# Norms taken into feed-forward, time mixing and channel mixing: three unrolled batch pipelines for nine separate stages

**Profile.** The page is one execution under the profiler, slowest core; times in us unless marked ns, Lnnn a source line. Parts: engine busy times, 40 slices in busy tenths (PEclk is TensorE's granted clock), DMA queues, the critical chain, the costliest instruction groups (busy, mean ns, idle before and its releaser), DMA issues. The chain is left out here.

```text
span 4349.4 us, 84799 instructions
## 1 busy us (share of the span) xinstructions
PE 3323.9 (76%) x26708; PEld 2561.5 (59%) x26708; DVE 2678.6 (62%) x6232; ACT 2060.3 (47%) x6499; POOL 1509.6 (35%) x1299
## 2 busy tenths in 40 slices
PE   3599999999999999999994835987254347429885
PEld 1378777777777787777782614765122235227663
DVE  5477877877787788777774546321289855463220
ACT  2477767776777777677753221322042132303221
POOL 0133323333233333333320002888424400007887
PEclk9799999999999999999996956989666669659887
DMA  1322322232223223222321040222300000122223
GB/s 49 87 75 65 76 73 68 66 82 68 66 66 79 72 65 76 75 66 68 83 50 44 0 127 15 40 41 41 59 3 0 0 6 0 42 85 39 41 41 37
DMA packets 512786, 232.48 MB, mean 53 GB/s; under 512 B 217857, under 2 KB 488193, under 8 KB 512386
## 3 DMA queue, kind: packets, MB, share of 16 engines
q1 hardware_dynamic: 467042, 193.72, 17.4%
q0 software_dynamic: 45056, 33.59, 5.6%
q10 hardware_dynamic: 288, 0.13, 0.0%
HBM read 149.51 MB, written 77.86 MB: 52 GB/s over the span
## 5 line engine op out<-in xcount | busy, mean ns | idle before, releaser
L894 POOL TENSOR_TENSOR gd_delta_d<-gd_delta,gd_end_decay 128x512 f32<-128x512 f32 x128 | 187.1, 1483 | 959.1 <-DVE gd_delta L1011 959.1
L626 PE MATMUL gd_W<-gd_w_all,gd_ht 128*128 128x512 f32 x512 | 272.2, 657 | 40.0 <-POOL gd_ht L882 19.4
L914 POOL TENSOR_TENSOR gd_v_s<-gd_v_s,gd_minus_root_k 128x512 f32<-128x512 f32 x128 | 130.4, 1040 | 347.7 <-DVE gd_minus_root_k L961 347.7
L945 DVE TENSOR_TENSOR_SCAN gd_decay<-gd_alpha,gd_four_ident 128x512 f32<-128x512 f32 x128 | 248.3, 1941 | 4.1 <-PEq L685 4.1
L626 PE MATMUL gd_Y<-gd_w_all,gd_ht 128*128 128x512 f32 x512 | 243.3, 598 | 1.6 <-ACT gd_v_s L777 1.6
L1478 POOL DMA_INDIRECT out_x<-moe2x_made,moe2x_token x128 | 210.6, 1645 | 40.7 <-issue 38.1
L1478 POOL DMA_INDIRECT moe_acc<-moex_made,moex_token x128 | 210.3, 1643 | 40.7 <-issue 38.1
L817 ACT ACTIVATE gd_sq_o<-gd_o 128x128 f32<-128x128 f32 x512 | 151.8, 297 | 111.5 <-DVE gd_o L1028 86.5
L1617 DVE TENSOR_TENSOR moe2x_biased<-moe2x_down,moe_b_all 128x512 f32<-128x512 f32 x32 | 22.1, 692 | 293.0 <-PE moe2x_down L1536 293.0
L1617 DVE TENSOR_TENSOR moex_biased<-moex_down,moe_b_all 128x512 f32<-128x512 f32 x32 | 22.1, 692 | 289.5 <-PE moex_down L1536 289.5
L618 PE MATMUL gd_Y<-gd_k_t 128*128 128x128 f32 x1024 | 146.0, 302 | 60.6 <-ACT gd_k_t L777 60.6
(11 more groups left out here) (435 smaller groups left out, 9632.0 us busy)
## 6 DMA issues: line engine op xcount, KB each, us to landing
gd_alpha<-alpha_dram SPq DMA_DIRECT2D x64, 512.0 KB, 3.7
neg_dram<-gd_neg_lt SPq DMA_DIRECT2D x128, 256.0 KB, 3.1
gd_inv<-inv_dram SPq DMA_DIRECT2D x64, 512.0 KB, 4.2
gd_inv_t<-inv_dram SPq DMA_DIRECT2D x64, 512.0 KB, 5.4
inv_dram<-gd_base_w SPq DMA_DIRECT2D x128, 64.0 KB, 2.6
moe_rows<-nm_stage SPq DMA_DIRECT2D x32, 256.0 KB, 2.3
gd_base_a<-neg_dram SPq DMA_DIRECT2D x64, 64.0 KB, 2.7
moe_acc<-m_X SPq DMA_DIRECT2D x1, 4096.0 KB
```

Of the source, the lines that this page charges most:

```text
L626: nc.tensor.matmul(bank[bank_of(name, g)][:, :], ht[:, :], w_all[:, n, g * 512:(g + 1) * 512], start=True, stop=True).then_inc(filled[bank ...
L894: tt(delta_d[g][:, :, :], delta[g][:, :, :], bc(end_decay[c % 2][:, g, :], P), ALU.mult).then_inc(made["delta_decayed"], 1)
L914: tt(v[:, :, :], v[:, :, :], bc(minus_root_k[:, g, :], P), ALU.mult).then_inc(made["v_scaled"], 1)
L945: nc.vector.tensor_tensor_scan(flat(decay[g]), alpha[:, g * 512:(g + 1) * 512], flat(four_ident), 0.0, ALU.mult, ALU.add).then_inc(made["s ...
```

**Old kernel.**

| what | value |
|---|---|
| time, median of 3 runs (lowest to highest) | 4345.29 us (4345.23 to 4357.82) |
| time of the profiled execution, its span | 4351.15 us, 4349.4 us |
| busy share of the span: TensorE, VectorE, ScalarE, GpSimd | 76%, 62%, 47%, 35% |

**Reference program.**

```python
ln(x)  = (x - mean(x)) / sqrt(var(x) + 1e-5)
rms(x) = x / sqrt(mean(x*x) + 1e-6)

# block a, its end: a = rms-normed delta-rule attention added to ln(x)
x = x + (a + square(relu(rms(a) @ W_fc)) @ W_proj)
# experts: 8 experts, each takes its top 2048 tokens
x = x + moe(ln(x))
# block b
n  = ln(x)
h  = ln(n) * ln1_g + ln1_b;  hx = shifted by one token
k, v, r = (mix of h and hx) @ wk, wv, wr;  r = sigmoid(r)
n  = n + (r * wkv_scan(k, v)) @ wo      # running maximum and two running sums over the tokens
h  = ln(n) * ln2_g + ln2_b;  hx = shifted by one token
kk = square(relu((mix of h and hx) @ cwk))
rr = sigmoid((mix of h and hx) @ cwr)
x = x + (n + rr * (kk @ cwv))
# experts again
x = x + moe(ln(x))
```

**Modification.** The separate norm stages, the second load of x and the copy back are gone from these places. Three functions are written out over the batches, each engine's tasks in a fixed order per step, with the batch that each task works on given as an offset to the step. Most buffers are doubled. In time mixing `a_keep`, `a_new` and `f_keep * num` go from VectorE to GpSimd, and the scaling into `M.X1` from VectorE to ScalarE. The expert layers stay as they are, but for the copy back.

```diff
 def build(nc, I, out):
-        load_phase(nc, M, I, "reload")
-        norm_phase(nc, M, "nf", M.X1, 1e-6, rms=True)
-        ffn_phase(nc, M, I, "ffa", I["W_fc"], I["W_proj"])
...
-        norm_phase(nc, M, "nm", M.X, 1e-5, rows=rows)
-        moe_phase(nc, M, I, "moe", rows, acc, M.X)
-        rwkv_phase(nc, M, I)
-        norm_phase(nc, M, "nm2", M.X, 1e-5, rows=rows)
+        ffn_fused_phase(nc, M, I, rows)
+        moe_phase(nc, M, I, "moe", rows, acc)
+        rwkv_phase(nc, M, I, acc, rows)
 def rwkv_phase(nc, M, I, source, rows):
-        norm_phase(nc, M, "n1", M.X, 1e-5, eps2=1e-5, keep=M.X1, affine=(V("ln1_g"), V("ln1_b")))
-        rwkv_mix_phase(nc, M, I, V)
-        norm_phase(nc, M, "n2", M.X1, 1e-5, affine=(V("ln2_g"), V("ln2_b")))
-        rwkv_channel_phase(nc, M, I, V)
+        rwkv_mix_phase(nc, M, I, V, source)
+        rwkv_channel_phase(nc, M, I, V, rows)

+def ffn_fused_phase(nc, M, I, rows):
+        def run(s0, *tasks):
+            for task, ahead in tasks:
+                if 0 <= s0 + ahead < B:
+                    task(s0 + ahead)
+        STEPS = range(-3, B + 4)
+        # sync: x in 4 pieces; after each batch's g_staged the rows go to DRAM
+        # gpsimd
+                run(n, (sum_x, 1), (square_last, 0))
+        # tensor
+                run(n, (lift, 0), (turn_in, 1), (turn_out, -3), (lower, -1))
+        # scalar
+            def squares(b):
+                for j in range(TPB):
+                    last = nc.scalar.activation(sq_f[:, j, :], M.X1[:, b * TPB + j, :], ACT.Square, accum_out=sum_f[b % 2][:, j:j + 1])
...
+                run(n, (clip(0), 0), (squares, 3), (clip(1), 0), (root, -2), (clip(2), 0), (scale_f, 2), (clip(3), 0), (copy_ht, 1),
+                    (scale_g, -2), (keep, -3))
+        # vector
+                run(n, (add, -2), (measure, -2), (unit_of_f, 3), (square(0), 0), (unit_of_g, -2), (square(1), 0), (square(2), 0))

 def rwkv_mix_phase(nc, M, I, V, source):
+        STEPS = range(-4, B + 2)
+        # sync: the accumulator in 4 pieces into M.X
+        # vector, ahead of the steps: bn_stats of all 64 tiles, scales and shifts of both norms
+        # tensor
+                run(n, (project, 2), (turn_in, 3), (output, -1))
+        # scalar
+                run(n, (scale, 4), (take_k, 2), (keep, 3), (first_exps, 1), (take_v, 2), (take_h, 3), (second_exps, 1), (take_r, 2))
+        # gpsimd
+            def arguments(b):
...
+                tt(a_keep[p][:, :], peak[p][:, 0:S], peak[p][:, 1:], ALU.subtract)
+                tt(a_new[p][:, :], ks[p][:, :], peak[p][:, 1:], ALU.subtract).then_inc(a_ready, 1)
...
+            def part_of_fa(b):
...
+                tt(fa[p][:, :], f_keep[p][:, :], num[:, 0:S], ALU.mult).then_inc(fa_part, 1)
+                run(n, (output, -1), (with_v, 0), (arguments, 1), (part_of_fa, 0))
+        # vector
+                run(n, (maxima, 1), (sums, 0), (add, -1))

 def rwkv_channel_phase(nc, M, I, V, rows):
+        F_AHEAD, G_BEHIND = 4, 2
+        # tensor
+                run(n, (lift, 0), (receive, 0), (turn_in, 2), (turn_out, -3), (lower, -1))
+        # gpsimd
+                run(n, (differ, 1), (square(POOL_F[0]), 0), (square(POOL_F[1]), 0), (sum_x, 0))
+        # scalar: roots takes both norms' roots (Sqrt), open_r the gate (Sigmoid)
+                run(n, (clip(0), 0), (clip(1), 0))
+                if measures(n):
+                    roots(n)
+                run(n, (clip(2), 0), (clip(3), 0), (scale_f, F_AHEAD), (scale_g, -G_BEHIND), (take_h, 2), (open_r, 0))
+        # vector: measure takes bn_stats of M.X1 four batches ahead and of M.X two behind, units the reciprocals
+                run(n, (add, -2))
+                if measures(n):
+                    measure(n)
+                run(n, (square(DVE_F[0]), 0))
+                if measures(n):
+                    units(n)
+                run(n, (mix, 1), (square(DVE_F[1]), 0), (keep, -3))
```

More of the change, by code:

```diff
@@ new lines, in _, with sum_x, square_last @@
+            to = rows.rearrange("(b t p) d -> b p t d", p=P, t=TPB)
+            for b in range(B):
+                sp.wait_ge(g_staged, b + 1)
+                sp.dma_start(to[b], stage_g[b % 2][:, :, :]).then_inc(rows_out[b % 2], 16)
+            for p in range(2):
+                sp.wait_ge(rows_out[p], 16 * (B // 2))
+        @block.gpsimd
+        def _(pool):
+            def sum_x(b):
+                pool.wait_ge(x_in[b * PIECES // B], 16)
+                nc.gpsimd.tensor_tensor(M.X[:, ts(b), :], M.X[:, ts(b), :], M.X1[:, ts(b), :], ALU.add).then_inc(summed, 1)
+            def square_last(b):
+                f = NF - 1
+                pool.wait_ge(relu_done, NF * b + f + 1)
+                if b >= 2:
+                    pool.wait_ge(down_done, b - 1)
+                nc.gpsimd.tensor_tensor(hid[b % 2][:, f, :], relu[:, f, :], relu[:, f, :], ALU.mult).then_inc(last_squared, 1)
+            for n in STEPS:
+                run(n, (sum_x, 1), (square_last, 0))
@@ new lines, in turn_out, with lower @@
+            def turn_out(b):
+                pe.wait_ge(g_staged, b + 1)
+                if b:
+                    pe.wait_ge(kept, b)
+                for j in range(TPB):
+                    last = nc.tensor.transpose(turn_g[:, j * P:(j + 1) * P], stage_g[b % 2][:, j, :], M.ident[:, :])
+                last.then_inc(g_turned, 1)
+            def lower(b):
+                pe.wait_ge(squared, (NF - 1) * (b + 1))
+                pe.wait_ge(last_squared, b + 1)
+                if b >= 2:
+                    pe.wait_ge(added, b - 1)
@@ new lines, in clip, with task, root @@
+            def clip(f):
+                def task(b):
+                    act.wait_ge(up_done, NF * b + f + 1)
+                    if b:
+                        if f < NF - 1:
+                            act.wait_ge(squared, (NF - 1) * (b - 1) + f + 1)
+                        else:
+                            act.wait_ge(last_squared, b)
+                    nc.scalar.activation(relu[:, f, :], up[f][:, :], ACT.Relu).then_inc(relu_done, 1)
+                return task
+            def root(b):
+                act.wait_ge(g_var, b + 1)
+                if b >= 2:
+                    act.wait_ge(g_scaled, b - 1)
+                nc.scalar.activation(root_g[b % 2][:, :], var[b % 2][:, :], ACT.Sqrt, bias=eps_g[:, :]).then_inc(g_rooted, 1)
@@ L1207, in _, with link, add @@
-            in_pairs(dve, square, add)
+            tt, ts1 = nc.vector.tensor_tensor, nc.vector.tensor_scalar
+            links = [0]
+            def link(ins):
+                ins.then_inc(chain, 1)
+                links[0] += 1
+                dve.wait_ge(chain, links[0])
+            def add(b):
+                dve.wait_ge(down_done, b + 1)
+                dve.wait_ge(summed, b + 1)
+                x = M.X[:, ts(b), :]
+                tt(flat(x), down[b % 2][:, :], flat(x), ALU.add).then_inc(added, 1)
@@ new lines, in measure @@
+            def measure(b):
+                p = b % 2
+                dve.wait_ge(added, b + 1)
+                for j in range(TPB):
+                    last = nc.vector.bn_stats(stats[p][:, j, :], M.X[:, b * TPB + j, :])
+                link(last)
+                even, odd = stats[p][:, :, 0:3], stats[p][:, :, 3:6]
+                if b >= 2:
+                    dve.wait_ge(g_rooted, b - 1)
+                tt(mean[p][:, :], even[:, :, 1], odd[:, :, 1], ALU.add)
+                link(tt(tmp[p][:, :], even[:, :, 1], odd[:, :, 1], ALU.subtract))
+                tt(var[p][:, :], even[:, :, 2], odd[:, :, 2], ALU.add)
+                link(tt(tmp[p][:, :], tmp[p][:, :], tmp[p][:, :], ALU.mult))
+                ts1(mean[p][:, :], mean[p][:, :], 0.5, None, ALU.mult)
+                link(ts1(var[p][:, :], var[p][:, :], 1.0 / D, None, ALU.mult))
+                nc.vector.scalar_tensor_tensor(var[p][:, :], tmp[p][:, :], 0.25, var[p][:, :], ALU.mult, ALU.add).then_inc(g_var, 1)
@@ L1211, with moe_phase @@
 PARTS = 5
-def moe_phase(nc, M, I, tag, rows, acc, back=None):
+def moe_phase(nc, M, I, tag, rows, acc):
     with Space(nc, tag) as g:
@@ L1683, in _, with run @@
+        PIECES = 4
+        x_in = [s.sem(f"x_in{n}") for n in range(PIECES)]
+        block = s.block()
+        ts = lambda b: slice(b * TPB, (b + 1) * TPB)
+        STEPS = range(-4, B + 2)
+        def run(n, *tasks):
+            for task, ahead in tasks:
+                if 0 <= n + ahead < B:
+                    task(n + ahead)
         @block.sync
         def _(sp):
+            size = NT // PIECES
+            x = source.rearrange("(t p) d -> p t d", p=P)
+            for n in range(PIECES):
+                sp.dma_start(M.X[:, n * size:(n + 1) * size, :], x[:, n * size:(n + 1) * size, :]).then_inc(x_in[n], 16)
@@ L1742, in _, with scale, keep @@
-            in_pairs(act, take, exponentials)
+            def scale(b):
+                if b >= 2:
+                    act.wait_ge(turned, b - 1)
+                for j in range(TPB):
```

(194 more changed lines are left out.)

570 lines of the change are left out of this document (332 added, 238 removed).

**After the run.** The kernel now needs 6.4% less time.

The changed kernel took 4081.64 us in the median of 4 runs (4066.46 to 4083.74), against 4349.91 us for the kernel before (median of 4 runs, 4345.23 to 4357.82). The ratio on record is 0.9362, with an interval of 0.9346 to 0.9377; the two medians divided give 0.938. The profiled execution took 4083.74 us and has a span of 4082.0 us, 267.4 less than that of before.

The account below looks back on a forecast made before the run. The prediction took 930 us of replaced stages to lie wholly on the path and each new pipeline to be paced by its fullest engine. Pipelines of 185 + 325 + 219 = 729 us save 201: 4,145 us, range 4,085 to 4,210.

Parts of the forecast that it names:

- each pipeline is paced by its fullest engine: All three pipelines: operations of norms, reload and copy back join the batches, each pipeline paced by its fullest engine.
- The steps of about 10 us in feed-forward and 11.5 in channel mixing, and the time for fill and drain: Feed-forward: 160 us of steps plus 25, 185 for 252; channel mixing: 184 plus 35, 219 for 296.
- Time mixing, 17 us a step: Time mixing: three operations go from VectorE to GpSimd, step 17 us for 18.8; stage with vectors' load 325 for 382.
- The table loads of channel mixing as part of its step: Channel mixing: Sqrt and Sigmoid alternate on ScalarE, each costing a 1.28 us table load, within ScalarE's 9.5 us per batch.
- The sum: Replaced stages: 185 + 325 + 219 = 729 us for 930, so 201 us less.
- The way to the other side, steps whose work adds up instead of overlapping: Three pipelines: waits between engines chain steps to 16, 24, 17 us, about 1,020; kernel 4,435 us; slower given 0.03.

**Why the prediction was right in its direction and too small.**

The forecast was 4,145 us, 201 less than before, and the kernel took 4081.6, 268 less. The main cause of the measured outcome is that the work of five norms and most of a reload now runs beside the matmuls and scans of other batches, instead of before and after them. 930 us of stages that ran one after the other became 650 of three pipelines, 281 less, and each pipeline is not much longer than its fullest engine is busy. The old stages with their loops merely written out took 4309.5 us: straight code gives 45 us of the 268. The new feed-forward with all offsets between batches set to 0, the same instructions and the same merged stage, took 382.5 us for 144.8, worse than the 251.8 of the separate stages, and the kernel 4308 us. So for feed-forward, 107 of the 281 us, two runs show that it is the overlap. For time mixing and channel mixing the first of these runs excludes straight code, but no run took their offsets away, and none put back the work that channel mixing gave to GpSimd; there the overlap is read from the traces.

**That each pipeline is paced by its fullest engine: right for two of the three.** In the steady stretch of feed-forward TensorE is busy 78.8 of 78.8 us, in time mixing VectorE 184.1 of 185.6. In channel mixing the step is TensorE's own 9.0 us and a wait of 0.85 for the gate that ScalarE makes. VectorE is busy 9.6 us of that step, the most of all, and the forecast had no sum for it there.

**The steps of about 10 us in feed-forward and 11.5 in channel mixing, and the time for fill and drain: here the prediction failed.** The engines' sums behind the steps were 8.2 and 8.5 us (TensorE, ScalarE) in feed-forward, and about 10 in channel mixing. To both 1.5 us a step were added without a reason given, in effect an allowance for waits between engines, and 25 and 35 us for fill and drain (the first and last steps, in which not all engines have work). The trace has 7.88 and 9.86 us a step, and 19 us for the rest in either stage (144.8 less 16 times 7.88; 176.6 less 16 times 9.86). Feed-forward came out 40 us shorter than forecast (144.8 for 185), channel mixing 42 (176.6 for 219). Of these 82 us, 34 are the allowance: in its steady stretch feed-forward's TensorE never waits, and channel mixing's waits 0.85 us a step for 1.5. Fill and drain make 22. The engines' own sums, too dear by 0.6 and 1.0 us a step, make 26: in feed-forward ScalarE is busy 7.2 us a step for the 8.5 forecast, and TensorE's 7.88 for 8.2 is the step.

**Time mixing, 17 us a step: right in size, in part by luck, and wrong in what makes it up.** It takes 16.87 us, from 18.28, and 320.3 us with the vectors for 325 forecast. The forecast gave VectorE 13.5 busy us per batch after three operations left it, and GpSimd 12, said that the two stretch each other, and took 17 without a sum for it. They are 16.7 and 14.0: VectorE's sum, 16.5 before, did not fall at all. Three of its operations in the kernel before (start, length, operation):

```profile
3322.27 0.69 DVE L1815 TENSOR_TENSOR tm_fb<-tm_f_keep,tm_den 128x512 f32<-128x512 f32 x1 [0.19 <-DVE tm_num L1811]
3322.99 0.69 DVE L1816 TENSOR_TENSOR tm_fb<-tm_fb,tm_f_new 128x512 f32<-128x512 f32 x1
3323.72 0.69 DVE L1819 SCALAR_TENSOR_TENSOR tm_fb<-tm_r,tm_fb 128x512 f32<-128x512 f32 x1
```

And its timeline for one batch of the changed kernel:

```profile
3117.78 1.92 DVE L2013 TENSOR_TENSOR_SCAN tm_peak<-tm_decay_row,tm_k 128x512 f32<-128x512 f32 x1
3119.73 1.57 DVE L2015 SCALAR_TENSOR_TENSOR tm_top<-tm_k,rw_vec,tm_peak 128x512 f32<-128x512 f32 x1
3121.23 2.28 DVE L2020 TENSOR_TENSOR_SCAN tm_den<-tm_e_keep,tm_e_new 128x512 f32<-128x512 f32 x1
3123.43 1.99 DVE L2024 TENSOR_TENSOR_SCAN tm_num<-tm_e_keep,tm_ev 128x512 f32<-128x512 f32 x1
3125.34 1.51 DVE L2029 TENSOR_TENSOR tm_fb<-tm_f_keep,tm_den 128x512 f32<-128x512 f32 x1
3126.89 1.64 DVE L2030 TENSOR_TENSOR tm_fb<-tm_fb,tm_f_new 128x512 f32<-128x512 f32 x1
3128.56 1.64 DVE L2032 SCALAR_TENSOR_TENSOR tm_fb<-tm_r,tm_fb 128x512 f32<-128x512 f32 x1
3130.24 3.35 DVE L2034 RECIPROCAL tm_inverse<-tm_fb 128x512 f32<-128x512 f32 x1
```

The three `tm_fb` operations took 0.69 us each before, when GpSimd was idle beside them, and take 1.5 to 1.6 now, when its longer list has it at work there; the reciprocal, with one input, takes 3.35 us as ever. With the three moved operations put back on VectorE alone the step is 17.38 us and the kernel 4081.2 us, the same time within the measurement. With only the loops of the old stages written out the step is 18.08 us. So of the 1.41 us that a step became shorter, 0.2 are straight code, 0.7 the new order of the tasks with its doubled buffers, which took VectorE to 99% busy, and 0.5 the move. The Trainium skill, SBUF — State Buffer, section "Who interferes with whom", states that a VectorE instruction with two inputs in SBUF contends with a GpSimd instruction that reads SBUF. The trace agrees: 0.69 us became 1.5 to 1.6 for operations with two inputs, and 3.35 stayed 3.35 for the one with a single input.

**The table loads of channel mixing as part of its step: right that they are there, too dear.** They are 33 of 1.28 us, 42 us of ScalarE's time. With the roots taken by the other table's function, so that none is left in the steps, channel mixing took 168.6 us for 176.6: 8 us. The rest was hidden beside TensorE and VectorE, each busy 98% of a steady stretch without the loads.

**The sum.** The replaced stages gave 281 us where 201 were forecast: the three pipelines came out 40, 5 and 42 us shorter, the old stages were 2 us longer than the sum took them, and 9 us between the first expert layer and the next transfer were not in it. 14 us were lost again in stretches without an edit, 11 of them ahead of the first replaced stage.

**The way to the other side, steps whose work adds up instead of overlapping,** did not come about. It is what the pipeline does when its offsets are taken away: 23.9 us a batch in feed-forward, for 7.88.

**What to carry to other kernels.**

Where stages run one after the other and each fills one engine, lay the light stage's work into the heavy one's steps, a batch or more apart, and cost a step from the fullest engine's sum: in feed-forward that alone was the step, and in channel mixing, with three nearly full engines, one hand-over added 0.85 us to TensorE's. Which offsets would have been enough was not measured; the runs have those of this kernel and none. Be wary of moving two-input operations from VectorE to GpSimd where the two already overlap: here 3.1 us moved made the step 0.5 shorter, as other operations on VectorE became longer. Look for what is left outside the pipelines: here TensorE still stands idle for 45 us between the first expert layer and time mixing, 9 before the first transfer, 8 for the vectors, and 28 for the accumulator and the statistics. And ask of a merged norm what it does for TensorE: its transposes cost 0.87 us a batch of eight in a full stream at the full clock, and 1.1 us for four in a stage of their own at half of it.

**What the runs showed of the hardware that was not expected.**

- VectorE's busy time contains the time in which it is held up. In channel mixing it was busy 86.7 of 88.7 us, which looked like the pace; yet with ScalarE relieved the step fell from 9.86 to 9.24 us, and one operation on 128x8 elements, the sum of the means, fell from 431 to 181 ns in the mean without an edit to it. In the changed kernel's steady stretch it lies beside an operation of GpSimd and ends with it:

```profile
3410.94 1.04 POOL L2216 TENSOR_TENSOR cm_hid<-cm_relu 128x512 f32<-128x512 f32 x1 [1.85 <-ACT cm_relu L2235]
3411.22 0.79 DVE L2321 TENSOR_TENSOR cm_mean<-cm_stats 128x8 f32<-128x8 f32 x1
```

  Without the table changes GpSimd's operation ends 0.7 us before the sum starts, and the sum takes 0.17 us.
- The granted clock made the cost of taking the overlap away larger than the sum of the chain: one lift took 6.47 us at a granted clock of 0.57, after TensorE had idled 3.7 us, transposed for 1.1 and idled 0.7, and 3.60 us in the pipeline, where the clock is 1.00 in the steady stretch.
- A change of table on ScalarE cost 1.28 us and hardly more. The timeline of channel mixing in the changed kernel, with the load between two activations:

```profile
3417.06 0.78 ACT L2271 ACTIVATE cm_h<-cm_turn_f,rw_vec 128x512 f32<-128x512 f32 x1
3417.85 1.28 ACT L2277 ACT_TABLE_LOAD   x1
3419.14 0.60 ACT L2277 ACTIVATE cm_rr<-cm_rps 128x512 f32<-128x512 f32 x1
```

  The load starts 0.01 us after the one ends, and the next starts 0.01 us after the load. The Trainium skill, ScalarE: Activation LUTs, section "What ACT_TABLE_LOAD costs", gives 1283 ns for the load, which agrees, and 1380 ns more for a drain, which does not show here.
- The stretch ahead of the first replaced stage, without an edit in any of these kernels, ended between 2294.1 and 2306.0 us in six traces. VectorE's waits in it for one kind of transfer of the delta rule are 99 us in all before the change and 115 after it, but they don't explain this: in the kernel without table changes they are 118 us, and the stretch ends at 2294.6. Why is open, and differences of some 10 us between two kernels should be read from the stage, not from the whole.
